# Narrow-head attention phases: scores issued one step ahead, norms and residual moved, and part of VectorE's work given to GpSimd

**Trace summary.** How to read it: one execution, slowest core, us unless ns; L and a number is a source line. 1 busy time by engine, 2 the same in 40 slices (tenths; PEclk the granted TensorE clock), 3 DMA queues, 4 the chain that set the end, 5 groups by cost and what they waited for, 6 DMA issues and landing times. The chain is left out here.

```text
span 5629.4 us, 106000 instructions
## 1 busy us (share of the span) xinstructions
PE 4818.2 (86%) x31986; PEld 3248.3 (58%) x31986; DVE 2994.4 (53%) x6991; ACT 3007.6 (53%) x8008; POOL 2001.8 (36%) x2265
## 2 busy tenths in 40 slices
PE   8788888888699999987888885777768888999999
PEld 5456665566466666653555553444445556777777
DVE  5445555555433434344677674777756664333333
ACT  1266666666487877731555553544545554444443
POOL 0166676666321212200555443444444441000000
PEclk9999999999799999998888896887877779999999
DMA  5611111111100000047222210000000001000000
GB/s 168 204 47 45 50 42 46 46 43 48 35 19 13 18 15 18 13 121 239 90 75 79 75 51 24 18 19 20 15 27 28 28 28 48 8 11 7 9 9 8
DMA packets 245854, 268.85 MB, mean 48 GB/s; under 512 B 46587, under 2 KB 210696, under 8 KB 245384
## 3 DMA queue, kind: packets, MB, share of 16 engines
q1 hardware_dynamic: 225160, 258.02, 15.0%
q10 hardware_dynamic: 20480, 8.40, 0.5%
HBM read 159.39 MB, written 106.97 MB: 47 GB/s over the span
## 5 line engine op out<-in xcount | busy, mean ns | idle before, releaser
L1318 POOL TENSOR_TENSOR att_ex<-att_ex,att_rc 128x616 f32<-128x616 f32 (+1 forms) x384 | 557.1, 1451 | 652.9 <-DVE att_rc L1658 652.8
L448 POOL TENSOR_TENSOR att_pr<-att_ex,att_rc 128x308 f32<-128x308 f32 x512 | 386.1, 755 | 859.9 <-DVE att_rc L929 859.9
L1374 ACT ACTIVATE att_pT<-att_psT 77x1024 f32<-77x1024 f32 (+1 forms) x384 | 390.6, 1017 | 369.7 <-PE att_psT L1480 368.5
L2126 ACT ACTIVATE moe_u<-moe_ps,moe_b 128x512 f32<-128x512 f32 x512 | 346.9, 688 | 440.7 <-PE moe_ps L2159 433.7
L1480 PEld LDWEIGHTS att_psT<-att_ident,att_ex 128*77 128x77 f32 (+1 forms) x3072 | 404.1, 169 | 284.4 <-issue 232.2
L1480 PE MATMUL att_psT<-att_ident,att_ex 128*77 128x128 f32 (+1 forms) x3072 | 507.5, 318 | 42.8 <-ACT att_pT L1374 35.7
L1368 ACT ACTIVATE att_ex<-att_sc 128x616 f32<-128x616 f32 (+1 forms) x384 | 317.5, 827 | 377.9 <-DVE att_sc L1643 218.7
L2167 PEld LDWEIGHTS moe_ps<-moe_w,moe_u 128*128 128x128 f32 x4096 | 477.3, 192 | 60.7 <-issue 60.7
L2167 PE MATMUL moe_ps<-moe_w,moe_u 128*128 128x128 f32 x4096 | 477.8, 275 | 0.0
L2159 PE MATMUL moe_ps<-moe_hT,moe_w 128*128 128x512 f32 x1024 | 464.2, 596 | 0.0
L549 ACT ACTIVATE att_ex<-att_sc,att_mx 128x77 f32<-128x77 f32 x1024 | 354.2, 348 | 186.8 <-DVE att_mx L923 184.6
(11 more groups left out here) (231 smaller groups left out, 9370.2 us busy)
## 6 DMA issues: line engine op xcount, KB each, us to landing
shifted_scores<-pos_stage SPq DMA_DIRECT2D x256, 312.0 KB, 4.1
att_p_sb<-shifted_scores SPq DMA_DIRECT2D x128, 623.5 KB, 3.9
att_x_raw<-x SPq DMA_DIRECT2D x64, 256.0 KB, 2.8
att_x_res<-x SPq DMA_DIRECT2D x64, 256.0 KB, 2.9
x<-att_h SPq DMA_DIRECT2D x48, 256.0 KB, 2.9
x<-att_x_new SPq DMA_DIRECT2D x32, 256.0 KB, 2.4
att_kvT<-in_ctxT SPq DMA_DIRECT2D x48, 154.0 KB, 2.4
pos_xi<-in_x ACTq DMA_DIRECT2D x128, 32.0 KB, 3.7
```

What stands on the lines that cost most here:

```text
L448: nc.gpsimd.tensor_tensor(pr[:, i % NB, :].rearrange("p (h k) -> p h k", h=G), ex[:, i % NB, :].rearrange("p (h k) -> p h k", h=G), over(r ...
L1318: nc.gpsimd.tensor_tensor(ev, ev, over(rc[:, u % 2, :], 2, keys), ALU.mult).then_inc(probs.sem, 1)
L1374: nc.scalar.activation(pT[:, u % 2, :], psT[0:keys, :], ACT.Copy).then_inc(p_copied.sem, 1)
L2126: nc.scalar.activation(u[:, e % 2, f, :], ps1[f][:], ACT.Gelu, bias=b1[:, e, f:f + 1]).then_inc(active.sem, 1)
```

**Timings so far.**

| what | before |
| --- | --- |
| time, median of 3 (lowest to highest) | 5628.51 us (5623.92 to 5633.83) |
| profiled execution: time, span | 5631.16 us, 5629.4 us |
| busy over the span: PE, DVE, ACT, POOL | 86%, 53%, 53%, 36% |
| layer with position scores, 600 us of it: PE, DVE, ACT, POOL busy, granted clock | 493.40, 425.23, 325.26, 309.19 us, 0.88 |
| self-attention, 600 us of it | 453.30, 456.85, 298.24, 275.79 us, 0.81 |
| last cross-attention, 400 us of it | 336.54, 277.24, 212.00, 187.79 us, 0.79 |
| self-attention, per turn on POOL beside the units: root, norm (4 instructions), residual bias | 1.02, 1.73, 1.27 us |

**Computes.**

```python
# L2 (77 keys; position scores, feed-forward)
content = jnp.einsum('bqhe,bkhe->bhqk', q_head + r_w_bias, k_head)
attn = jax.nn.softmax((content + pos_shift) * scale, axis=-1)
ctx = jnp.einsum('bhqk,bkhe->bqhe', attn, v_head)
h = _layer_norm(q + jnp.einsum('bqhe,hed->bqd', ctx, w_o), ln1_g, ln1_b)
u = jax.nn.gelu(h @ ffn_w1 + ffn_b1)
x = _layer_norm(h + u @ ffn_w2 + ffn_b2, ln2_g, ln2_b)
# L3 (128 keys, then 77 keys)
q = _ln(latents, sa_ln_g, sa_ln_b)
x = latents + _mha(q, q, sa_in_w, sa_in_b, sa_out_w, sa_out_b)
qc = _ln(x, ca_q_ln_g, ca_q_ln_b)
kv = _ln(tokens, ca_kv_ln_g, ca_kv_ln_b)
x = x + _mha(qc, kv, ca_in_w, ca_in_b, ca_out_w, ca_out_b)
```

**Change tried.** In all three layers TensorE issues the scores of a unit one step earlier (the first unit of a turn in the last step of the turn before), so the projections of the next turn, the transposes of the normed input and their copies move to earlier steps, and the order of the shared bank with them. VectorE adds the residual between the sum and the subtraction of a step rather than after the reciprocal; the input's statistics move from steps 2 and 3 to 0 and 1, those of the context to the turn before. In the layer with position scores the last norm's shift, scale, gain and bias (eight VectorE instructions per turn) become six on GpSimd: four of 128x128 and two of 128x512. In the self-attention (`fold`) GpSimd first adds the two halves of each row of exponentials, and VectorE sums 64 numbers per head rather than 128.

```diff
+    half = keys // 2
+    fold = keys == P
+    ff = sb("ff", [P, 2, HN, half]) if fold else None
...
-    if post:
-        uses.append(("hid2", ffn1_out, -2, 3))
...
     if post:
+        uses.append(("hid2", ffn1_out, -2, 3))
+    uses.append(("xT", x_copied, 1, 1))
+    if post:
         uses.append(("hid3", ffn1_out, -2, 4))
-    uses += [("wo3", res_added, -1, 4), ("xT", x_copied, 1, 1)]
+    uses += [("wo3", res_added, -1, 4), ("k", k_copied, 1, 1), ("q", q_copied, 1, 1)]
...
-    uses += [("wo0", res_added, 0, 1), ("k", k_copied, 1, 1), ("q", q_copied, 1, 1)]
+    uses.append(("wo0", res_added, 0, 1))
...
+            def add_halves(T, d, u):
+                if T.has(d) and fold:
+                    ev = ex[:, u % EX, :].rearrange("p (h k) -> p h k", h=HN)
+                    wait(pool, exped, T, d, u + 1)
+                    nc.gpsimd.tensor_tensor(ff[:, u % 2, :, :], ev[:, :, 0:half], ev[:, :, half:keys], ALU.add
+                                            ).then_inc(folded.sem, 1)
+
...
+            def scale_z(T, d):
+                if T.has(d):
+                    wait(pool, z_normed, T, d, 1)
+                    nc.gpsimd.tensor_tensor(x_new[:], x_new[:], over(rows[:, 1, :], 1, QUAD), ALU.mult).then_inc(z_scaled.sem, 1)
+
+            def shift_z(T, d):
+                if T.has(d):
+                    wait(pool, z_scaled, T, d, 1)
+                    nc.gpsimd.tensor_tensor(x_new[:], x_new[:], over(rows[:, 2, :], 1, QUAD), ALU.add).then_inc(done.sem, 1)
+
             def body(T):
                 for j in range(UN):
                     lower(T, j)
+                    add_halves(T, *back(j, 1))
                     normalise(T, *back(j, 1))
-                    if j == 2 and ctx is not None:
+                    if j == 0 and ctx is not None:
                         root(T, 1, c_stats, c_st[:], c_root)
                         norm(T, 1, c_st[:], c_raw[:], c_nrm[:], c_root, c_normed, c_turned, 1)
-                    if j == 4 and pre:
+                    if j == 1 and pre:
                         root(T, 1, x_stats, x_st[:], x_root)
+                    if j == 2 and pre:
                         norm(T, 1, x_st[:], x_raw[:], x_nrm[:], x_root, x_normed, x_turned, 1)
-                    if j == 5 and bo is not None and T.has(0):
+                    if j == 4 and bo is not None and T.has(0):
                         wait(pool, res_in, T, 0, 16)
                         nc.gpsimd.tensor_tensor(x_res[:, T.par(0), :, :], x_res[:, T.par(0), :, :], over(bo[:], 1, QUAD),
                                                 ALU.add).then_inc(res_made.sem, 1)
-                    if j == 5 and post:
+                    if post and j == 5:
                         root(T, -1, y_stats, y_st[:], y_root)
                         norm(T, -1, y_st[:], h[:, T.par(-1), :, :], y[:], y_root, y_normed, y_turned, -1)
-                    if j == 7 and post:
+                    if post and j == 7:
                         root(T, -2, z_stats, z_st[:], z_root)
+                    if post and j == 0:
+                        norm(T, -3, z_st[:], z[:], x_new[:], z_root, z_normed, x_stored, -3)
+                    if post and j == 1:
+                        scale_z(T, -3)
+                    if post and j == 2:
+                        shift_z(T, -3)
 
...
                 for j in range(UN):
                     copy_probs(T, *back(j, T_LAG))
                     if j == 3:
-                        copy_ctx(T, 1)
+                        copy_x(T, 1)
                     if j == 5:
-                        copy_x(T, 1)
-                    if j == 7:
                         copy_q(T, 1)
                     exponential(T, j)
                     copy_heads(T, *back(j, O_LAG))
+                    if j == 2:
+                        copy_ctx(T, 1)
                     if post and j < FF:
...
-                    if j == 6:
+                    if j == 4:
                         spread_k(T, 1)
...
-            def scores(T, u):
-                if T.has(0):
-                    b, p = u // 2, T.par(0)
+            def scores(T, d, u):
+                if T.has(d):
...
+                    wait(pe, left, T, d, u - 1)
...
             def body(T):
                 for j in range(UN):
-                    scores(T, j)
+                    scores(T, (j + 1) // UN, (j + 1) % UN)
                     turn_probs(T, *back(j, T_LAG))
                     if j == 0:
                         out_product(T, -1, 1)
...
                     if j == 3:
-                        turn_ctx(T, 1)
+                        turn_x(T, 1)
                     if j == 4:
                         out_product(T, -1, 3)
                     if j == 5:
-                        turn_x(T, 1)
+                        queries(T, 1)
                     if j == 6:
                         out_product(T, 0, 0)
-                    if j == 7:
-                        queries(T, 1)
+                    if post and j == 7:
+                        turn_y(T, -1)
                     heads(T, *back(j, O_LAG))
+                    if j == 2:
+                        turn_ctx(T, 1)
                     if post and j < FF:
                         hidden(T, -2, j)
+                    if j == 4:
+                        the_keys(T, 1)
                     if post and j == 5:
                         ff_out(T, -2)
-                    if j == 6:
-                        the_keys(T, 1)
-                    if post and j == 7:
-                        turn_y(T, -1)
...
             def total(T, d, u):
                 if T.has(d):
-                    wait(dve, exped, T, d, u + 1)
-                    v.reduce_sum(sm[:, u % 2, :], ex[:, u % EX, :].rearrange("p (h k) -> p h k", h=HN), AX_X
-                                 ).then_inc(totalled.sem, 1)
+                    if fold:
+                        wait(dve, folded, T, d, u + 1)
+                        v.reduce_sum(sm[:, u % 2, :], ff[:, u % 2, :, :], AX_X).then_inc(totalled.sem, 1)
+                    else:
+                        wait(dve, exped, T, d, u + 1)
+                        v.reduce_sum(sm[:, u % 2, :], ex[:, u % EX, :].rearrange("p (h k) -> p h k", h=HN), AX_X
+                                     ).then_inc(totalled.sem, 1)
...
-            def scale_z(T, d, b):
-                if T.has(d):
-                    wait(dve, z_stats, T, d, 4)
-                    v.scalar_tensor_tensor(out=z[:, b, :], in0=z[:, b, :], scalar=z_st[:, 0, b:b + 1], in1=rows[:, 1, :],
-                                           op0=ALU.add, op1=ALU.mult).then_inc(z_scaled.sem, 1)
-
...
             def body(T):
                 for j in range(UN):
                     largest(T, j)
                     total(T, *back(j, 1))
+                    if post and j == 6:
+                        close_ff(T, -2)
+                    if j % 2 == 0:
+                        residual(T, 0 if j == 6 else -1, (j // 2 + 1) % QUAD)
                     subtract(T, j)
                     invert(T, *back(j, 1))
-                    if ctx is not None and j in (0, 1):
+                    if pre and j in (0, 1):
                         if j == 0 and T.has(1):
-                            wait(dve, c_in_s, T, 1, 16)
-                        stats(T, 1, (2 * j, 2 * j + 1), c_raw, c_bn, c_stats)
-                    if j == 0:
-                        residual(T, -1, 1)
+                            wait(dve, x_in_s, T, 1, 16)
+                        stats(T, 1, (2 * j, 2 * j + 1), x_raw, x_bn, x_stats)
+                    if pre and j == 1:
+                        moments(T, 1, x_bn, x_mv, x_stats)
+                        prepare(T, 1, x_mv, x_st, x_stats, x_normed, w["eps"])
                     if j == 1:
                         copy_v(T, 0)
-                    if ctx is not None and j == 1:
-                        moments(T, 1, c_bn, c_mv, c_stats)
-                        prepare(T, 1, c_mv, c_st, c_stats, c_normed, w["ceps"])
-                    if j == 2:
-                        residual(T, -1, 2)
-                    if pre and j in (2, 3):
-                        if j == 2 and T.has(1):
-                            wait(dve, x_in_s, T, 1, 16)
-                        stats(T, 1, (2 * j - 4, 2 * j - 3), x_raw, x_bn, x_stats)
-                    if pre and j == 3:
-                        moments(T, 1, x_bn, x_mv, x_stats)
-                        prepare(T, 1, x_mv, x_st, x_stats, x_normed, w["eps"])
-                    if j == 4:
...
-                    if j == 6:
-                        residual(T, 0, 0)
+                    if ctx is not None and j in (6, 7):
+                        ctx_stats(T, 2, j - 6)
...
-                        if j < QUAD:
-                            scale_z(T, -3, j)
-                        if 1 <= j <= QUAD:
-                            shift_z(T, -3, j - 1)
-
...
+            def ctx_stats(T, d, part):
+                if part == 0 and T.has(d):
```

(76 more changed lines are left out.)

**After the run.** Run time went up by 1.1%.

The changed kernel takes 5689.15 us (median; 5685.45 to 5699.70), the kernel before 5631.17 us (5623.92 to 5636.64): ratio 1.0107, 95% interval 1.0089 to 1.0125. It is slower by 58 us.

The account below looks back on a forecast made before the run. The prediction held that no engine is full in the self-attention and waits bind the steps. Its layer terms, -110 - 60 + 75 = -95 us, gave 5535 us, range 5450 to 5615.

Parts of the forecast that it names:

- The circle in the self-attention: Self-attention: multiply, add, sum, subtraction, reciprocal and hops take 5.2 us per unit; near 46.5 us per turn, +75 us.
- the gain of the moved scores: Self-attention: scores one step ahead remove most of VectorE's 165 us wait, but the added halves cost more.
- the -110 us of the layer with position scores: Layer with position scores: about a third of 312 us of score waits and scaling is gained, -110 us.
- a chain that would bind: Layer with position scores: the gelu is among the chains that bind once score waits and scalings go; no separate size.
- Last cross-attention: -60 forecast: Last cross-attention: scores one step ahead gain 60 us of VectorE's 171 us wait for scores.
- The way to a slower end: Self-attention circle costs 100 us; GpSimd's norm work and ScalarE's gelu hold other layers to -80 together: 5649 us; slower 0.09.

**Why the prediction was wrong.**

The main cause of the measured 58 us: in the self-attention GpSimd adds the halves of a unit only behind the multiplication of the unit before, and that waits for a reciprocal that stands behind a sum and a subtraction. This closes a circle of 5.16 us per unit. Without the halves alone the kernel took 5527.19 us instead of 5689.15, its self-attention 631.0 us instead of 788.2. With all the work kept and only the multiplication put one step later it took 5557.90 us.

The forecast was a sum of three terms: -110 us for the layer with position scores, +75 for the self-attention and -60 for the last cross-attention, 5535 us in all.

- **The circle in the self-attention was forecast, and its size nearly right.** Forecast: 5.2 us per unit, 46.5 us per turn, +75 us for the layer. Measured: 5.16 us, 47.3 us, +93 us (695.2 to 788.2). Two errors cancel in the 5.2: the halves took 1.27 us, not the estimated 1.06, and the reciprocal with its hops took less than the forecast 0.45 (0.27 us from its start to the multiplication's). The forecast's 1.13 us for the subtraction stands in no row (its like, the maximum, took 1.21), but in the round shown the reciprocal did start 1.13 us behind the subtraction. That the circle would eat the gain of the moved scores was right too: without it the layer gains 64 us.
- **The step that failed is the -110 us of the layer with position scores.** It went from 771.1 to 785.5 us, +14. The prediction took a third of two sums of rows there, VectorE's waits for scores (181 us) and the scalings that leave VectorE (131 us), and put the new place of VectorE's reads of the feed-forward and the residual there at nothing.
  - The scalings were worth nothing: put back on VectorE in the changed kernel, the layer took 772.7 us, 13 less than with GpSimd's six instructions. They weren't 131 us of work either: a scaling took 1.3 us next to a running GpSimd multiplication and 0.34 us without one.
  - The wait for scores did go (181 to 28 us), and other waits took its place: for the exponential, the feed-forward, the residual and the values. Without the halves, the scores put back into their own step made VectorE wait 241.6 us longer for them, and the layer only 18 us longer.
  - The reads cost: the change had put VectorE's reading of the feed-forward and of the residual ahead of the next unit's maximum. There the longest gap between two maxima of a turn, around the feed-forward, grew from 8.8 to 11.9 us, while the other seven shrank from 5.2 to 4.9. Put back behind the reciprocal, these reads gave 30.5 us in this layer, and the longest gap was 8.8 us again.
  - ScalarE's gelu, which the prediction named as a chain that would bind, is on the path as well: a relu in its place gave 31.6 us. It was there before the change, so it explains no part of the +14. These changes were run singly, so their sum isn't shown.
- **Last cross-attention: -60 forecast, -35 measured** (575.5 to 540.6 us). The forecast drew it from the waits for scores, and that isn't what brought it: without the halves and with the scores back in their own step, VectorE waited 115.4 us for them there and the layer still took 521.2 us (-54). The gain comes with the other moves, and that its direction and its order of size fit the forecast is luck. With the same code this layer took from 516.3 to 544.4 us in five kernels; the reason is open.
- **The way to a slower end was named, at 5649 us,** with 100 us for the circle and -80 for the other two layers. The circle's layer lost 93; the others gave 20 together. So it failed in the two other layers, and the chance of 0.09 was far too small for an outcome that only asked for one layer to give nothing.

**What to carry to other kernels.**

Before work goes to an idle engine, draw the circle: the engine takes its list in order, so a new early operation stands behind the late one of the unit before, and the busy shares (39% of the span for GpSimd, 49% for VectorE) don't show that both engines wait for each other. If the late one can lag a step more, that alone may open the circle: here it gave 131 us of the 162 us back. The added work still didn't pay: without it the kernel was 31 us faster than with the circle opened.

A wait read from a row isn't a gain until the next wait behind it is known. Take one step of the stage and ask which instruction would be last if this wait were zero; here, where the work of four engines passes through one bank, the next waits took nearly all of it. The same holds for a busy time: it can hold waiting for another engine, as the scalings of 0.34 us that took 1.3 show.

**What the runs showed of the hardware.**

GpSimd's addition of two full inputs of 128x512 took 1,268 ns, more than its multiplication of 128x616 by a factor repeated along the row (1,215 ns). The estimate of 1.06 us from the multiplication's rows was too low for that reason or another; the shapes alone don't settle it. By the Trainium skill, "GPSIMD Engine Reference", section "3.1 Elementwise — side-by-side cycle accounting", a two-input addition of 2,048 numbers per partition takes 4,497 ns; a quarter of that is an estimate of 1,124 ns, and the trace's 1,268 ns lie 13% above it.

The sum over 128x512 took 686 ns with the multiplication waiting for it (changed kernel) and with it running freely (multiplication one step later), so VectorE's reduction wasn't slowed by GpSimd. The Trainium skill, "SBUF — State Buffer", section "Who interferes with whom", says that VectorE's reductions never contend for the port that it shares with GpSimd; these rows agree.

VectorE's scalings of 128x128, with two inputs besides the factor per row, were slowed: in the kernel before, each of the 92 that took 1.2 us or more started while a GpSimd multiplication or subtraction was running and ended 0.14 to 0.16 us after it, and the 15 that took under 0.4 us started while none was.
